# A transformer block with a four-step gated FFN on one core: tail placed in the engines' written-out orders, one step's gates moved to the maxima banks, the last step by halves of tokens, batch 1 loaded on ScalarE's queue

## The chip, the core and the metric

The kernel runs on one core of one Trainium2 chip. A core has TensorE (PE), VectorE (DVE), ScalarE (ACT), GpSimd (POOL) and SyncE (SP); each works through its own list of instructions in order, and semaphores tie the lists together. The metric is device time in microseconds (us) of one execution.

## The reference, cut to what matters

Four batches (B = 4) of 512 tokens of width 128, 16 heads of width 8. For each batch:

```python
mod = (_silu(L0_c) @ L0_wmod)            # sa, ca, ga, sb, cb, gb per batch
h = _layernorm(x) * (1 + ca) + sa
x = x + ga * attention(h)                # causal, 16 heads, row maximum taken off, times WO
h = _layernorm(x) * (1 + cb) + sb
# FFN: batch is the *time* axis of a gated recurrence, tokens are its rows
ft = sigmoid(xt @ wf.T + c @ uf.T + bf)
it = sigmoid(xt @ wi.T + c @ ui.T + bi)
gt = tanh(xt @ wc.T + c @ uc.T + bc)
c = ft * c + it * gt                     # four steps, t = 0..3
h = tanh(x @ wo.T + c_final @ uo.T + bo) # needs the state after all four steps
x = x + gb * h
```

So the output of every batch waits for the fourth step of the recurrence, and that waits for the attention of batch 3.

## The kernel before, in words

The 64 (batch, head) pairs are worked in 16 groups of 4 heads (G = 16, group g belongs to batch g // 4). A group's causal score blocks are packed into 10 PSUM tiles of 512 columns (NBANK = 10, `bank_strips`), so there are 160 tiles. Each is computed twice:

- a `max` item: PE computes the scores (L812; L794 for the first group, in fp32) into one of the three banks `ps_max`, and DVE takes the row maxima out of it (L592, two instructions with their read-outs for tiles of two strips). PE may be three tiles ahead of DVE.
- an `exp` item: PE computes the transposed scores, less the maxima, into one of the two banks `ps_exp` (L827), and ACT writes the exponentials into `Pr` (L412). POOL zeroes the blocks on the diagonal (`mask`, L383).

Between the two stands a hand-over per group: POOL splits the maxima into three bf16 parts (`max_parts`, L372 to L375), PE transposes them (`maxT`, L884), ACT copies them (L488) and sends them by DMA (L492) into rows of the stacked operand `Qst`. Only then can the group's `exp` items run. `pv` items (L846, four per group; the first is the longest) multiply the exponentials with the values into `ps_out`. ACT copies `ps_out` to `oT` once per two groups (`out_copy`, L423), PE transposes it (`outT`, L889), DVE divides (`norm`, L576 and L577), PE transposes again (`attnT`, L894), multiplies with WO (`wo`, L900), and DVE adds x (L670). Then the second layer norm (`stat2` L634 and L637, `rstd2` on POOL L334 and L341, `apply2` L646, `lnT2` L756 and L505) and the FFN step of that batch: `gate_f`, `gate_i`, `gate_c` on PE (L906 with the state, L910 with the input, 512 columns each), tanh on ACT (L399), `forget` (L561) and `state` (L566, L569) on DVE. Operands of the score matmuls are three bf16 parts of q and k (`q`, `k`: ACT L478 and DVE L654; `mid_q`, `mid_k` L428; `lo_q`, `lo_k` L659 on DVE for batch 0, L359 on POOL later), spread by DMA into the stacks `Qst` and `Kst` (`load_slots`, L266). Rows of these stacks are first set by POOL (L326) and ACT (`ones_k`, L442); SP waits for both before it copies rows (L285) and starts the loads.

What sets the order is written out: `PE_ORDER`, `ACT_ORDER`, `DVE_ORDER` and `POOL_ORDER` list, per engine, which item comes next. `REPEATS` gives, for some `max` items, how often PE computes the same tile again into the same place. Everything that PE puts into the two banks `ps_shared` takes them in turn (`SHARED_AT`), and an item waits until the one two places before it has been drained.

The tail is not in these orders: after the last item each engine runs a block of code by hand. PE (L913 to L983): `last_outT` in two halves of tokens (L933), the state half of the three gates of step 3 (`gate_with_state`, L921) in the `ps_max` banks, `attn` transposed (L940), times WO (L946), the input part of the output for three pieces (`output_with_input`, L927), the transposed second norm (L955), the gates' input part (L960), the other five pieces (L927), then for each of 8 pieces (half of the tokens, batch) the state part (L977) and, two pieces later, a transpose of the result (L982). ACT (L516 to L538) copies `oT` (L520), `attnT` (L525), `h2T` (L528), takes the gates f and i over all 512 tokens and c by halves (L399), and tanh of each piece (L538). DVE (L681 to L734) divides (L689, L691), adds x and takes the statistics (L699, L703, L706), normalises (L712), updates the state, and for each piece multiplies (L727) and adds (L733). POOL takes the two roots (L390, L391). SP stores each piece (L307).

Of the kernel before, what the change touches and what calls it, by code (L numbers as in the profile page):

```python
# [38 lines left out]
REPEATS = {10: 2, 11: 2, 12: 1, 13: 1, 21: 1, 22: 2, 23: 2, 24: 2, 25: 2, 26: 2, 27: 2, 28: 2, 29: 1, 30: 1, 31: 1, 32: 1,  # L39
           38: 1, 39: 1, 40: 1, 41: 1, 42: 1, 60: 2, 61: 2, 62: 2, 63: 2, 81: 1}  # L40
# [19 lines left out]
max exp lnT1 exp max*2 exp max k exp max*2 exp max exp pv max*2 exp*2 maxT pv max*2 exp pv*2 max*2 exp*2 max q max exp*2 max  # L60
exp max*2 maxT exp*2 max pv exp max exp max pv exp max pv*2 max exp max exp*2 max*2 exp v max exp*2 max*2 pv exp max exp
max*2 maxT pv exp max exp outT max*2 exp max exp pv*2 exp max exp max maxT c0 max exp max exp pv exp*2 max*3 pv exp*2 attnT
pv exp max pv max*2 exp*2 outT max exp max maxT exp outT max*2 exp*2 max pv exp max exp max pv exp max*2 exp pv exp max exp
max pv max exp maxT wo max exp max exp pv max exp*2 max pv exp max*2 exp pv exp max exp pv max*2 exp*2 max v maxT exp*2 pv*2
max exp*2 max attnT exp max*2 exp pv max exp pv exp max*2 exp outT exp max exp wo maxT exp*2 max pv exp max*2 exp pv*2 exp pv
exp max*2 exp max lnT2 outT exp max exp gate_c max*2 exp*2 max pv exp max exp max maxT pv*2 exp*2 gate_f pv max exp max exp
# [55 lines left out]
def adaln_block(nc, x, wfirst, wqkv, WO, ffn, biases, c, wmod, out):  # L122
    ctx = ExitStack()
    with ctx:
# [889 lines left out]
```

## Time and profile before

| | us |
|---|---|
| runs before: median of 3 (lowest, highest) | 201.52 (200.41, 202.09) |
| the profiled execution's own time | 199.95 |
| its span, first to last instruction | 198.2 |
| outside the span | 1.75 |
| TensorE's granted clock, mean | 1.000 |

Times below are us from the start of the span. A timeline row gives start, length (of all merged instructions), engine, line, operation, out<-in, shapes and count; in brackets stands the idle time of the engine before it and what ended it. The chain of waits is followed back from the last instruction. Spans of matmuls are modelled and overlap, so PE's busy time overstates its work; the chain's rows, which do not overlap, show what one item takes.

### The profile page before, as it was taken

What the parts mean: (1) busy time and instruction counts of PE and PEld (TensorE: products, weight loads), DVE (VectorE), ACT (ScalarE), POOL (GpSimd) and SP (SyncE); (2) the same over time, 40 slices, a digit from 0 to 9 for tenths busy, and PEclk for the clock granted to TensorE, in tenths of its full rate; (3) what the DMA queues carried; (4) which work ended last, traced back from release to release, by engine and by line L of the source; (5) the groups of instructions that cost most, each with busy time, mean ns of one, the idle gap of its engine ahead of it and who ended that gap; (6) DMA issues with size and microseconds to landing.
All of it is one profiled execution on the core that took longest, in us unless ns stands there. A gap on an engine that the chain in (4) does not pass through costs nothing.

```text
span 198.2 us, 4503 instructions
## 1 busy us (share of the span) xinstructions
PE 182.0 (92%) x1457; PEld 86.9 (44%) x1458; DVE 165.8 (84%) x682; ACT 130.5 (66%) x260; POOL 83.4 (42%) x201
## 2 busy tenths in 40 slices
PE   6899979988999999989999999999999899968993
PEld 6745345424333442324344344344343334346871
DVE  2689999999999999999999999999899163146374
ACT  4454166858787768588769779888879577230551
POOL 5640106586153845167336346264562645004000
PEclk9999999999999999999999999999999999999999
DMA  5814273222000222200023220000000000000016
GB/s 156 215 44 156 96 225 85 92 83 87 6 0 12 70 82 96 85 2 0 6 81 107 85 69 3 2 2 6 2 2 3 4 0 3 0 0 2 0 29 186
DMA packets 14176, 10.83 MB, mean 55 GB/s; under 512 B 3068, under 2 KB 13820, under 8 KB 14076
## 3 DMA queue, kind: packets, MB, share of 16 engines
q1 hardware_dynamic: 12552, 9.94, 16.5%
q10 hardware_dynamic: 1600, 0.59, 1.2%
q8 instruction: 12, 0.20, 0.4%
q14 instruction: 12, 0.10, 0.2%
HBM read 2.36 MB, written 1.05 MB: 17 GB/s over the span
## 4 chain that ended last, share of the span: by engine, by line
PE 50%; DVE 32%; ACT 6%; issue 5%; POOL 2%; DMA 1%; ACTq 1%; POOLq 0%; DVEq 0%
DVE ps_max L592 19%; PE ps_out L846 10%; PE ps_max L812 9%; PE ps_exp L827 8%; ACT Pr L412 4%; DVE negm L592 4%; PE ps_shared L910 3%; PE ps_shared L906 3%; PE ps_max L794 3%; DVE z_sb L646 2%; PE ps_shared L875 2%; PE ps_shared L880 2%; DMA x_sb<-in_x 1%; PE ps_max L960 1%; PE ps_shared L756 1%
## 5 line engine op out<-in xcount | busy, mean ns | idle before, releaser
L592 DVE CUSTOM_DVE_ANT_0 ps_max<-ps_max,mask 128x512 f32<-128x512 f32 (+3 forms) x256 | 116.3, 523 | 1.9 <-PE ps_max L812 1.7
L412 ACT ACTIVATE Pr<-ps_exp 128x512 f32<-128x512 f32 x160 | 88.3, 599 | 26.8 <-PE ps_exp L827 25.8
L383 POOL TENSOR_SCALAR_AFFINE_SELECT Pr<-Pr 128x256 f32<-128x256 f32 (+1 forms) x96 | 44.6, 495 | 42.9 <-ACT Pr L412 40.0
L812 PE MATMUL ps_max<-Kst,Qst 64*128 64x384 bf16 (+3 forms) x300 | 53.3, 300 | 3.3 <-DVE negm L592 2.8
L827 PE MATMUL ps_exp<-Qst,Kst 64*128 64x128 bf16 (+3 forms) x256 | 49.9, 300 | 2.6 <-ACT Pr L412 2.1
L846 PE MATMUL ps_out<-Pr,Vst 128*18 128x128 f32 (+3 forms) x512 | 43.8, 437 | 0.3 <-issue 0.3
L592 DVE DVE_READ_ACCUMULATOR2_ANT negm<- 128x1 f32 x256 | 35.4, 138 | 0.0
L827 PEld LDWEIGHTS ps_exp<-Qst,Kst 64*128 64x128 bf16 x256 | 15.9, 94 | 34.1 <-ACT Pr L412 23.6
L812 PEld LDWEIGHTS ps_max<-Kst,Qst 64*128 64x128 bf16 x300 | 19.2, 94 | 24.2 <-DVE negm L592 15.9
L372 POOL CAST mparts<-negm 128x16 bf16<-128x16 f32 x16 | 3.5, 218 | 33.5 <-DVE negm L592 33.5
L846 PEld LDWEIGHTS ps_out<-Pr,Vst 128*18 128x18 f32 x512 | 10.2, 96 | 16.2 <-issue 14.3
L561 DVE SCALAR_TENSOR_TENSOR fc<-gates,state 128x512 f32<-128x512 f32 x4 | 3.0, 748 | 11.0 <-ACT gates L399 11.0
L478 ACT ACTIVATE parts_sb<-ps_shared 128x512 bf16<-128x512 f32 x8 | 4.8, 599 | 11.1 <-PE ps_shared L875 10.2
L646 DVE TENSOR_SCALAR z_sb<-x_sb,meanvar,rstd 128x128 f32<-128x128 f32 x28 | 9.3, 394 | 2.8 <-POOL rstd L341 2.8
L910 PE MATMUL ps_shared<-h2T,ffn_wT 128*128 128x512 f32 x18 | 9.4, 602 | 0.2 <-ACT h2T L505 0.2
L634 DVE BATCH_NORM_STATS2 stats<-x_sb 128x6 f32<-128x128 f32 x28 | 6.1, 276 | 3.7 <-DMA x_sb<-in_x 3.7
L875 PE MATMUL ps_shared<-hT,w_qkv 128*128 128x512 f32 x16 | 8.8, 632 | 0.2 <-DVE rem L654 0.2
L794 PE MATMUL ps_max<-k_first,q_first 32*128 32x512 f32 (+3 forms) x32 | 8.0, 464 | 0.1
L341 POOL TENSOR_TENSOR rstd<-rstd,m_half 128x4 f32<-128x4 f32 x7 | 7.3, 1047 | 0.6
L359 POOL TENSOR_TENSOR parts_sb<-rem,parts_sb 128x512 bf16<-128x512 f32 x6 | 6.9, 1155 | 0.2 <-ACT parts_sb L428 0.2
L762 PE MATMUL ps_out<-ident 128*128 128x128 f32 x28 | 5.3, 358 | 1.6 <-POOL ident L323 1.6
L906 PE MATMUL ps_shared<-state,ffn_wT 128*128 128x512 f32 x12 | 6.5, 627 | 0.0
(148 smaller groups left out, 213.4 us busy)
## 6 DMA issues: line engine op xcount, KB each, us to landing
Qst<-parts_sb SPq DMA_DIRECT2D x47, 64.0 KB, 2.3
Kst<-parts_sb SPq DMA_DIRECT2D x45, 64.0 KB, 2.1
out<-Pr SPq DMA_DIRECT2D x8, 128.0 KB, 2.0
x_sb<-in_x SPq DMA_DIRECT2D x3, 256.0 KB, 4.4
ffn_wT<-in_ffn SPq DMA_DIRECT2D x1, 512.0 KB, 3.9
wmod_sb<-in_wmod SPq DMA_DIRECT2D x1, 256.0 KB, 4.2
Qst<-Qst SPq DMA_DIRECT2D x2, 128.0 KB, 2.5
Kst<-Kst SPq DMA_DIRECT2D x2, 128.0 KB, 2.6
```

Of the source, the lines that this page charges most:

```text
L341: nc.gpsimd.tensor_tensor(out=rstd[:, m % 2, 1], in0=rstd[:, m % 2, 0], in1=m_half[:], op=ALU.pow).then_inc(ln_rstd, 1)
L383: last = nc.gpsimd.affine_select(out=blocks, in_=blocks, compare_op=ALU.is_ge, fill=0.0, base=0, pattern=[[0, blocks.shape[1]], [1, P]], c ...
L412: nc.scalar.activation(Pr[:, g % 2, k], ps_exp[n % 2][:], ACT.Exp, scale=SCALE).then_inc(exp_drained, 1)
L592: last = nc.vector.tensor_tensor_reduce(out=pb[:, c0:c0 + w], in0=pb[:, c0:c0 + w], in1=mask[:, S - w:S], scale=-1.0, scalar=-MASKED, op0= ...
L646: nc.vector.tensor_scalar(z_sb[:, m % 2, i], src[:, n, i], meanvar[:, m % 2, i, 0:1], rstd[:, m % 2, 1, i:i + 1], ALU.subtract, ALU.mult). ...
L794: last = nc.tensor.matmul(pb[:, c0:c0 + w], q_first[rows, P * i:P * (i + 1)], k_first[rows, 0:w], start=True, stop=True)
L812: last = nc.tensor.matmul(pb[:, c0:c0 + w], Qst[head_rows(h), b % 2, (h0 + h) // 2, P * i:P * (i + 1)], Kst[head_rows(h), b % 2, (h0 + h) ...
L827: last = nc.tensor.matmul(ps_exp[n % 2][:, c0:c0 + w], Kst[head_rows(h), b % 2, (h0 + h) // 2, P * j:P * (j + 1)], Qst[head_rows(h), b % 2 ...
L846: last = nc.tensor.matmul(ps_out[CW * x:CW * x + 2 * VW, P * j:S], v, Pr[:, g % 2, bk, c0:c0 + S - P * j], start=gg == 0 and j == 0, stop= ...
L875: fills(nc.tensor.matmul(pb[:], w_qkv[:, "qk".index(kind)], hT[:, n % 2], start=True, stop=True))
L906: nc.tensor.matmul(pb[:], ffn_wT[:, 4 + i], state2[:], start=True, stop=False)
L910: fills(nc.tensor.matmul(pb[:], ffn_wT[:, i], h2T[:, n], start=n == 0, stop=True))
```

## The change

1. The tail's items (`last_out`, `last_outT`, `last_norm`, `last_attnT`, `last_wo`, `last_x`, `last_rstd`, `last_z`, `last_lnT`, `gate_s`, `gate_h`, `out_h`, `last_gate`, `last_forget`, `last_state`) become items of the written-out orders. Only the loop over the 8 pieces stays behind them.
2. The gates of batch 2 (`late_i`, `late_f`, `late_c`) go to the `ps_max` banks instead of `ps_shared`. On PE one of them stands before the last four `pv` items and two behind; on ACT all three stand behind the copies of `oT`.
3. Of the last step the gates' state part is one matmul of 512 tokens per gate, and everything from the input part on is by halves of 256 tokens. The output's input part for batches 0 to 2 is one matmul of 512 tokens each. Pieces of the second half share the banks of the first (`ps_h`), and the transposes go to halves of the `ps_max` banks (`turned`), three pieces later instead of two (`LAG`).
4. The load of batch 1's x moves from SP's queue (sixth there) to ACT's queue (third there).
5. All four orders are rewritten. The parts split of the last group's maxima runs on DVE. The order of `wo` of batch 2 on DVE: behind the last `max` item instead of two items before it. At the start, DVE takes `stat1` of batch 1 and `mod` before `apply1` of batch 0, and ACT does `ones_k` behind `lnT1` of batch 0. Other items move by a few places, and `REPEATS` is another set.

```diff
-REPEATS = {10: 2, 11: 2, 12: 1, 13: 1, 21: 1, 22: 2, 23: 2, 24: 2, 25: 2, 26: 2, 27: 2, 28: 2, 29: 1, 30: 1, 31: 1, 32: 1,
-           38: 1, 39: 1, 40: 1, 41: 1, 42: 1, 60: 2, 61: 2, 62: 2, 63: 2, 81: 1}
+REPEATS = {10: 2, 11: 2, 18: 1, 19: 1, 20: 2, 21: 2, 22: 2, 23: 2, 24: 2, 25: 2, 26: 2, 27: 2, 28: 2, 29: 2, 30: 2, 31: 1, 32: 1, 33: 1, 50: 1, 52: 1, 77: 1, 78: 1, 79: 1, 80: 1, 100: 1}
...
 PE_ORDER = order("""
-mod lnT1 mod2 q k0 q0 k max*2 lnT1 max*10 q max*2 maxT max*2 k v max*2 exp max exp max exp max exp v exp max exp max*2 exp
+mod lnT1 mod2 q q0 k0 k max*2 lnT1 max*10 k v max*2 maxT max q max*3 v max exp max exp*2 max exp max exp max*2 exp maxT max
...
-attnT gate_i exp max exp max wo exp*2 pv max exp*2 lnT2 pv exp*2 pv*2 maxT exp*2 gate_f gate_c exp*2 gate_i exp*2 pv exp*2
-lnT2 pv exp*2 outT pv*2 exp*2 gate_c gate_f pv*4 gate_i
+max*2 exp*2 pv exp max*2 exp pv*2 exp max exp max pv lnT2 exp max exp max outT gate_c exp*2 gate_f maxT max exp pv exp max
+exp max pv*3 exp max*2 exp lnT2 attnT exp*2 max*2 gate_i exp max*2 exp wo exp*2 pv exp*2 pv exp maxT pv exp*2 gate_f gate_c
+pv exp*2 lnT2 gate_i exp*2 pv exp*2 pv exp*2 outT exp*2 pv*2 late_i pv*4 late_f last_outT late_c last_outT last_attnT out_h
+last_attnT last_wo out_h last_wo out_h gate_s*2 last_lnT gate_s gate_h last_lnT gate_h*2 out_h gate_h out_h gate_h*2
...
 ACT_ORDER = order("""
-silu ones_k lnT1 q q0 mid_q k mid_k lnT1 diag load q maxT k mid_q v exp*2 mid_k exp*4 maxT exp*8 v exp*3 maxT exp*9 maxT
+silu lnT1 ones_k q q0 mid_q k diag mid_k load lnT1 k v maxT q v exp*3 mid_k exp*3 maxT mid_q exp*11 maxT exp*3 bias exp*6
...
-exp*3 out_copy exp*2 lnT2 exp*2 outT gate_c exp*4 maxT exp*2 gate_f exp*2 attnT exp*2 gate_i exp*4 lnT2 exp*2 maxT exp
-out_copy exp gate_f exp*2 gate_c exp*2 gate_i exp*2 lnT2 exp*2 outT exp*2 gate_f gate_c gate_i
+maxT exp*4 out_copy lnT2 exp*2 outT gate_c exp*3 maxT exp*2 gate_f exp*2 lnT2 exp*2 attnT exp*2 gate_i exp*5 maxT exp*2
+gate_f gate_c out_copy lnT2 exp*4 gate_i exp*6 outT last_out*2 late_i late_f late_c last_attnT*2 last_lnT last_gate last_lnT
+last_gate*5
...
 DVE_ORDER = order("""
-stat1 silu apply1 mod stat1 mod2 q k0 apply1 lo_q k max*2 lo_k max*11 q max*3 k max*17 stat1 max*9 apply1 max*10 q max*5 k
-max*5 stat1 max ga max apply1 max*9 k max*13 q max*21 norm max*25 wo max norm max*9 stat2 max*2 wo max*2 apply2 max*6 norm
-max*2 stat2 max*3 apply2 max wo max*2 forget state forget stat2 apply2 state norm forget state
-""")
+stat1 silu stat1 mod apply1*2 mod2 q k0 lo_q k max*2 lo_k max*10 k max*10 q max*11 stat1 max*7 apply1 max*2 stat1 max*6 q
+max*3 k max*8 apply1 max*3 ga max*14 k max*12 q max*18 norm max*21 norm max*3 wo max*6 stat2 max*6 apply2 max*3 wo max*5
+stat2 max norm max*2 apply2 max*7 wo forget max_parts state stat2 apply2 forget state norm last_norm forget last_norm state
+last_x*2 last_z*2 last_forget last_state last_forget last_state
+""", {"max_parts": G - 1})
...
-rstd1 consts rstd1 v_clear max_parts*2 lo_k lo_q mask*2 max_parts halve_u mask rstd1 mask max_parts mask*2 max_parts mask*2
+rstd1*2 consts v_clear max_parts*2 lo_k mask lo_q max_parts mask*2 rstd1 halve_u mask max_parts rstd1 mask*2 max_parts mask*2
...
-mask*2 max_parts mask*2 max_parts mask*2 max_parts mask rstd2 mask*2 max_parts mask rstd2 mask max_parts mask*2 rstd2 mask*2
+mask*2 max_parts mask*2 max_parts mask*2 rstd2 max_parts mask*3 max_parts rstd2 mask*3 rstd2 mask*3 last_rstd*2
...
+LATE = ("late_f", "late_i", "late_c")
+LAG = 3
...
-        ps_piece = [*ps_exp, ps_out, *ps_half, *ps_max]
+        ps_h = [[*ps_exp, ps_out, ps_half[c]] for c in range(2)]
...
+        def turned(k):
+            return ps_max[k % 3][:, HALVES[k // 3 % 2][0]]
...
-            sp.dma_start(x_sb[:, 1], x[1].rearrange("(i p) d -> p i d", p=P)).then_inc(x_in[1], 16)
...
             act.dma_start(c_cols[:], c).then_inc(c_in, 16)
+            act.dma_start(x_sb[:, 1], x[1].rearrange("(i p) d -> p i d", p=P)).then_inc(x_in[1], 16)
             nc.scalar.preload_act_table(ACT.Exp)
...
+                if kind in LATE:
+                    i = LATE.index(kind)
+                    pe.wait_ge(max_drained, NBANK * G)
+                    pe.wait_ge(state_ready, B - 1)
+                    nc.tensor.matmul(ps_gate[i][:], ffn_wT[:, 4 + i], state2[:], start=True, stop=False)
+                    wait_drained(pe, "lnT2", B - 2)
+                    nc.tensor.matmul(ps_gate[i][:], ffn_wT[:, i], h2T[:, B - 2], start=False, stop=True).then_inc(late_filled[i], 1)
+                    continue
...
+                if kind == "gate_s":
+                    pe.wait_ge(late_drained[n], 1)
+                    pe.wait_ge(state_ready, B)
+                    nc.tensor.matmul(ps_gate[n][:], ffn_wT[:, 4 + n], state2[:], start=True, stop=False, skip_group_check=True)
+                    continue
+                if kind == "gate_h":
+                    c, i = divmod(n, 3)
+                    cols = HALVES[c][0]
+                    pe.wait_ge(last_h2T, c + 1)
+                    if c:
+                        pe.wait_ge(gate_ready, i + 1)
+                    nc.tensor.matmul(ps_gate[i][:, cols], ffn_wT[:, i], h2T[:, B - 1, cols], start=False, stop=True,
+                                     skip_group_check=True).then_inc(gate_filled, 1)
+                    continue
...
+                        nc.tensor.matmul(ps_h[0][n][:], ffn_wT[:, 3], h2T[:, n], start=True, stop=False, skip_group_check=True)
...
+            for k in range(len(pieces) + LAG):
                 if k < len(pieces):
                     c, t = pieces[k]
                     cols = HALVES[c][0]
                     if t == 0:
                         pe.wait_ge(state_ready, B + c + 1)
+                    if c:
+                        pe.wait_ge(h_ready, t + 1)
+                    nc.tensor.matmul(ps_h[c][t][:, cols], ffn_wT[:, 7], state2[:, cols], start=False, stop=True,
+                                     skip_group_check=True).then_inc(h_filled, 1)
+                if k >= LAG:
+                    c, t = pieces[k - LAG]
+                    pe.wait_ge(gate_ready, 6)
+                    if k - LAG >= 3:
+                        pe.wait_ge(y_ready, k - LAG - 2)
+                    pe.wait_ge(hg_ready, k - LAG + 1)
+                    for x, i in enumerate(HALVES[c][1]):
+                        last = nc.tensor.transpose(turned(k - LAG)[:, P * x:P * (x + 1)], hg[:, t, P * i:P * (i + 1)], ident[:])
                     last.then_inc(y_filled, 1)
```

## Rows read from the trace of the kernel before

**Rows 1.** The page: shares of the chain that ended last, by engine.

```profile
PE 50%; DVE 32%; ACT 6%; issue 5%; POOL 2%; DMA 1%; ACTq 1%; POOLq 0%; DVEq 0%
```

**Rows 2.** Windows A:B, length, busy us of PE, PEld, DVE, ACT, POOL, clock, DMA.

```profile
90.00:120.00 30.00, 28.85 (x279) 12.40 (x278) 29.83 (x129) 24.34 (x52) 14.08 (x39) 1.00 0.18 57
```

**Rows 3.** Waits, DVE: who waited for whom, us in total, times, longest.

```profile
DVE ps_max L592 <- PE ps_max L812: 1.7, 5, 0.5
```

**Rows 4.** Timeline where the maxima end.

```profile
149.96 0.68 DVE L670 TENSOR_TENSOR x_sb<-ps_shared,x_sb 128x512 f32<-128x512 f32 x1
...
152.04 0.13 DVE L592 DVE_READ_ACCUMULATOR2_ANT negm<- 128x1 f32 x1
...
154.19 0.22 POOL L375 TENSOR_TENSOR mparts<-mrest,mparts 128x16 bf16<-128x16 f32 x1
...
154.55 0.22 PE L884 MATMUL ps_shared<-ident_b,mparts 128*128 128x128 bf16 x1 [0.94 <-POOL mparts L375]
```

**Rows 5.** Chain of waits, from the last hand-over on: start, length, item.

```profile
157.01 0.86 PE ps_shared L906 x2
...
162.28 0.57 PE ps_exp L827 x3
...
169.85 2.28 PE ps_out L846 x32
172.13 1.05 PE ps_shared L906 x2
...
177.47 0.44 PE ps_shared L940 x4
...
184.04 2.59 PE ps_max L960 x12
186.63 0.86 PE ps_shared L927 x4
```

**Rows 6.** Timeline of the tail.

```profile
166.25 1.08 ACT L412 ACTIVATE Pr<-ps_exp 128x512 f32<-128x512 f32 x2 [0.30 <-PE ps_exp L827]
...
167.41 1.35 POOL L383 TENSOR_SCALAR_AFFINE_SELECT Pr<-Pr 128x512 f32<-128x512 f32 x3 [2.03 <-ACT Pr L412]
...
174.67 0.65 ACT L520 ACTIVATE oT<-ps_out 128x256 f32<-128x256 f32 x2
...
179.33 0.49 DVE L699 TENSOR_TENSOR x_sb<-ps_shared,x_sb 128x128 f32<-128x128 f32 x2 [1.99 <-PE ps_shared L946]
...
181.84 0.60 DVE L712 TENSOR_SCALAR z_sb<-x_sb,meanvar,rstd 128x128 f32<-128x128 f32 x2
...
182.87 0.56 ACT L528 ACTIVATE h2T<-ps_shared,mod 128x256 f32<-128x256 f32 x1 [4.48 <-PE ps_shared L955]
...
188.62 1.03 PE L977 MATMUL ps_exp<-state,ffn_wT 128*128 128x256 f32 x4
...
194.47 1.08 DVE L733 TENSOR_TENSOR Pr<-ps_max,x_sb 128x256 f32<-128x256 f32 x3
```

**Rows 7.** Timeline of the start.

```profile
1.34 0.48 ACTq L403 DMA_DIRECT2D c_cols<-in_c  x1
...
3.21 0.44 SPq L279 DMA_DIRECT2D x_sb<-in_x  x1
...
4.27 1.89 ACT L442 ACTIVATE Kst<-two_ones 128x2048 f32<-128x2048 f32 x1
...
6.36 1.12 DVE L646 TENSOR_SCALAR z_sb<-x_sb,meanvar,rstd 128x128 f32<-128x128 f32 x4 [1.32 <-POOL rstd L341]
...
6.86 1.01 PE L756 MATMUL ps_shared<-ident,z_sb 128*128 128x128 f32 x4 [0.52 <-DVE z_sb L646]
...
7.78 0.87 DVE L634 BATCH_NORM_STATS2 stats<-x_sb 128x6 f32<-128x128 f32 x4 [0.17 <-DMA x_sb<-in_x]
8.69 0.38 DVE L637 BATCH_NORM_AGGREGATE meanvar<-stats 128x2 f32<-128x6 f32 x4
...
14.30 0.69 DVE L592 CUSTOM_DVE_ANT_0 ps_max<-ps_max,mask 128x512 f32<-128x512 f32 x1
```

More of the change, by code:

```diff
@@ L60 @@
[L60 to L64, printed above, removed]
@@ L721, in _ @@
             pieces = [(c, t) for c in range(2) for t in range(B)]
-            for k in range(len(pieces) + 2):
+            for k in range(len(pieces) + LAG):
                 if k < len(pieces):
@@ new lines, in _ @@
+                if kind == "last_attnT":
+                    pe.wait_ge(attn_ready, B)
+                    pe.wait_ge(last_attn, n + 1)
+                    for i in HALVES[n][1]:
+                        last = nc.tensor.transpose(ps_half[n][:, P * i:P * (i + 1)], attn[:, i], ident[:])
+                    last.then_inc(last_attnT, 1)
+                    continue
+                if kind == "last_wo":
+                    pe.wait_ge(last_attnT_copied, n + 1)
+                    for i in HALVES[n][1]:
+                        last = nc.tensor.matmul(ps_half[n][:, P * i:P * (i + 1)], attnT[:, P * i:P * (i + 1)], wo_gated[:, B - 1], start=True, stop=True)
+                    last.then_inc(last_wo, 1)
+                    continue
@@ L885, in _ @@
                                               mparts[:, n % 2], ident_b[:]))
+                elif kind == "last_outT":
+                    pe.wait_ge(out_drained, G // 2 + n)
+                    for i in HALVES[n][1]:
+                        last = nc.tensor.transpose(pb[:, P * i:P * (i + 1)], oT[:, 1, P * i:P * (i + 1)], ident[:])
+                    last.then_inc(last_outT, 1)
                 elif kind == "outT":
@@ L924, in output_with_input @@
-            def output_with_input(k):
-                c, t = pieces[k]
-                cols = HALVES[c][0]
-                nc.tensor.matmul(ps_piece[k][:, cols], ffn_wT[:, 3], h2T[:, t, cols], start=True, stop=False)
-            for c, (_, tiles) in enumerate(HALVES):
-                take_shared(f"last_half{c}", n)
-                pe.wait_ge(out_drained, G // 2 + c)
-                for i in tiles:
-                    last = nc.tensor.transpose(ps_half[c][:, P * i:P * (i + 1)], oT[:, 1, P * i:P * (i + 1)], ident[:])
-                last.then_inc(last_outT, 1)
@@ L935, in _ @@
-            gate_with_state(0)
-            for c, (_, tiles) in enumerate(HALVES):
-                pe.wait_ge(attn_ready, B)
-                pe.wait_ge(last_attn, c + 1)
-                for i in tiles:
-                    last = nc.tensor.transpose(ps_half[c][:, P * i:P * (i + 1)], attn[:, i], ident[:])
-                last.then_inc(last_attnT, 1)
-            gate_with_state(1)
-            for c, (_, tiles) in enumerate(HALVES):
-                pe.wait_ge(last_attnT_copied, c + 1)
-                for i in tiles:
-                    last = nc.tensor.matmul(ps_half[c][:, P * i:P * (i + 1)], attnT[:, P * i:P * (i + 1)], wo_gated[:, n], start=True, stop=True)
-                last.then_inc(last_wo, 1)
@@ L965, in _ @@
-            output_with_input(B - 1)
-            output_with_input(B)
-            for i in range(3):
-                pe.wait_ge(gate_ready, (1, 2, 4)[i])
-                output_with_input(B + 1 + i)
-            for k in range(len(pieces) + 2):
+            for k in range(len(pieces) + LAG):
                 if k < len(pieces):
```

260 lines of the change are left out of this document (143 added, 117 removed).

## The prediction

> **What bounds the kernel now.** I read the page's chain first: half of it lies on PE and a third on DVE [rows 1]. That average hides two regimes, so I read the windows next. In the middle DVE is busy 29.83 of 30 us [rows 2], and over the whole span DVE waited for a score tile only five times, 1.7 us in all [rows 3]. So from the first maxima (14.30) [rows 7] to the last (152.17) [rows 4] the time is DVE's own list, 137.9 us. From there PE takes over. The parts reach PE at 154.55 [rows 4]; then PE works through gates, exponentials and products until the last `pv` ends at 172.13 [rows 5]; the tail follows, with the state-and-output matmuls from 188.62, DVE's last addition at 195.55 [rows 6], and 2.65 us of stores to 198.2. The forecast is therefore a sum of four stretches: start, DVE's list, hand-over to last `pv`, tail. I make it against the profiled execution (span 198.2, 199.95 with the 1.75 around it), and carry the difference to the median of the runs, 201.52.
>
> **PE's prices.** 512 fp32 columns cost 0.86, so a gate (state and input) costs 1.72, 256 columns 0.43; an `exp` tile costs 0.57 / 3 = 0.19 or a little more, say 0.22; four `pv` of a group 2.28; four transposes 0.44, and the eight instructions of `wo` twice that, 0.9; the last gates' input part 2.59, four instructions of an output piece 0.86, thus 0.43 a piece [rows 5].
>
> **The tail, from the end of the last `pv`.** Before, it takes 188.62 - 172.13 = 16.5 us to the first state-and-output matmul [rows 5, 6]. PE's work in it: one gate 1.72, `last_outT` 0.44, state halves 3 x 0.86 = 2.6, `attn` transposed 0.44, `wo` 0.9, eight pieces 3.44, norm transposed 0.44, gates' input 2.6: 12.5 us. So 4.0 us of PE are idle, and the rows show where. ACT copies `oT` only at 174.67, behind that one gate, though `pv` ended at 172.13. Later the chain x (179.33), statistics, root, z (181.84), h2T (182.87) has little to hide behind [rows 6].
>
> After, ACT copies `oT` at once (two halves, 0.65) while PE does `late_f`; then `late_c`, the transposes, and the 0.86 pieces of output fill the gaps. Work grows by one gate, since one of the three stands before the last `pv` and not two: 12.5 + 1.7 = 14.2. I walked it, taking P for the end of `pv`: `late_f` to P + 1.7, first `outT` half 1.9, `late_c` 3.7, first `attnT` half 4.1, piece 5.0, first `wo` half 5.6, piece, second `wo` half 6.9, piece 7.8, two state parts 9.5. Beside it DVE: the state of step 2 needs `late_c` drained (P + 4.6) and two operations, so 6.1; from x over statistics and root to z it takes 2.5, as before (179.33 to 181.84 [rows 6]): z at 8.6, 0.9 before PE is free for it. h2T takes ACT 0.56 to 10.5, and the first gate half can start at 10.6, just when PE has ended the third state part. All else runs to 14.2 with no slack to speak of: the first half's new state is ready at 14.05. I allow 0.2 for misses: 14.4. By PE's work alone it cannot be under 14.2; if half of the old idle time comes back it is 16.2.
>
> The eight pieces: before 188.62 to 195.55 = 6.9 us [rows 6]. PE's work is 8 x (0.43 + 0.22) = 5.2, plus filling and draining. With three matmuls ahead instead of two the start no longer waits; by PE 3 x 0.43 + 5 x 0.65 = 4.5 to the last state part, then tanh, product, transpose, sum, some 1.7: 6.2. The new waits (`h_ready` of the same bank, `gate_ready` 6, `y_ready` three back) fall behind work that is done by then. Range 5.8 to 7.0. The stores stay at 2.65.
> Tail and pieces: 14.4 + 6.2 + 2.65 = 23.25 against 198.2 - 172.13 = 26.07, a gain of 2.8 (0 to 3.4).
>
> **From the hand-over to the last `pv`.** Before 172.13 - 154.55 = 17.6 [rows 4, 5]. After there are two paths. ACT: PE does one `pv`, two `exp`, two gates, the last `pv`, two `exp` and `lnT2` in 5.8, plus its latency 6.05; ACT has `lnT2` (0.8) ahead of the last ten exponentials (10 x 0.54 = 5.4) and a gate (0.7) among them, to 12.9 (both taken from the 0.54 of 512 columns and the 0.56 of 256 columns with scale and bias [rows 6]); the mask 1.35 [rows 6], to 14.4. PE: the last two `pv` of group 14 follow the last `exp` tile at about 13.2, then `late_i` 1.72, to 14.9. Then 2.28: 17.2, and I take 17.3. Gain 0.3 (-0.7 to 1.0). One thing is late here if z of batch 2 is late: POOL has `rstd2` of batch 2 ahead of the mask of group 14, but that mask is wanted only 2.7 us after it is done.
>
> **The parts split on DVE.** Before, POOL ends it 154.41 - 152.17 = 2.24 after the last maximum [rows 4]. After, DVE does `wo` and `forget` (0.6 to 0.7 each, 512 columns like L670 [rows 4]) first and then four small operations. No row shows these on DVE; its read-out of 0.13 [rows 4], four times and without any wait, makes 0.5 the low end, POOL's 2.2 the high one. I take 0.8, near the read-out, for DVE's operations of few columns have fixed cost: ready 2.1 after the last maximum. Gain 0.1 (-1.4 to 0.4).
>
> **DVE's list.** Ahead of the last maximum stand the same items, but for `wo` of batch 2: 0.6 of its 0.68 goes out [rows 4], for its neighbours overlap it a little. Against that, PE now has `gate_i` (1.72) two tiles before the end and, nearer the start, k and v (0.86 each) right behind tile 11; DVE reaches its remainder of k one tile sooner than before. Three banks cover about 2.1 us, PE needs 2.4 with the repeats and ACT's copy, so 0.3 is lost there; in other places the stalls move but the total of 1.7 [rows 3] stays. Net gain 0.3 (-1.2 to 0.8). The other `REPEATS` are PE time where PE waits for DVE anyway.
>
> **The start.** DVE now takes `stat1` of batch 1 and `mod` ahead of `apply1` of batch 0. Before, z started at 6.36 while x of batch 1 landed only at 7.7 (issued at 3.21; the statistics waited for it until 7.78) [rows 7]. After, it is issued behind ACT's second load, at 1.87 instead of 3.21 [rows 7], 1.34 sooner. Landing at best 2.1 sooner, since less data is ahead of it, 5.6; at worst 6.4. I take 6.05. Then statistics 0.87 + 0.38 and `mod` 0.2: z at 7.55, 1.2 later than 6.36 (0.8 to 1.6). Everything up to the first score tile hangs on z: `lnT1`, h, q, k. Nothing hides it; it is carried to the first maximum, from which on DVE is the bound. What DVE saves there, 1.0 for the second `apply1` [rows 7], is worth 0.1, since DVE waits for ACT's part of k at that point. `ones_k` (1.89 on ACT) now stands behind h: q's first part slips by another 0.3, hidden by PE's own queue, but SP's row copies wait for it, and with them the stack loads. Its end slips from 6.16 to some 10.6, of which I count 4.4 less the time that SP then waited for q's parts anyway: about 2 us later landings. Tile 10 is the first that needs them, and the ten tiles before it take DVE 7 us or more (a strip of 512 columns is 0.69, and some tiles have two strips), so I take nothing; up to 1 us if the landings are later. Loss of the start: 1.1 (0.7 to 2.5).
>
> What a page of the Trainium skill says bears on that landing. In "DMA: Bandwidth & Descriptors", section "Issuing engines are not separate DMA queues", transfers started by several engines interleave on the same 16 DMA engines, and starting them elsewhere saves only issue time. By this rule the landing would be 7.7 - 1.34 = 6.4 and the loss at the start 1.5, against the change by 0.35 us more.
>
> **Sum.** -2.8 - 0.3 - 0.1 - 0.3 + 1.1 = -2.4; 0.1 back for rounding of stalls: -2.3. Span 195.9; to the median: 201.5 - 2.3 = 199.2 us.
>
> **Rivals.**
> A, likeliest (0.50): the tail gains about 3 and the start gives a good 1 back: 199.2, its own range 198.2 to 200.3.
> B (0.17): x of batch 1 lands by 5.0, or the walk of the tail is too careful; the start costs nothing: 201.5 - 3.7 = 197.8. For it: at 1.87 only the first three transfers are ahead. Against: two queues share the data engines.
> C (0.26): the tail's idle time returns in other places. The walk has no slack at the first gate half and at the state, and every fp32 item of 0.86 that stands before a ready short one adds its length. With 16.2 instead of 14.4: -0.5, 201.0.
> D (0.07), the other side: PE's clock falls at the start. PE idled 0.52 us before its transposes of z at 6.86 [rows 7]; now it idles 1.7. If the clock goes from 2.4 to 1.2 GHz there, PE's work from there to the first tile (four projections of 0.86 and nearly 2 us of short items) takes up to twice as long, +5: 201.5 - 2.3 + 5 = 204.2. It decides from the point where that idle time is enough to lower the clock. Against it: the granted clock is 1.00 in the window shown [rows 2] and 1.000 over the span, though PE idled over 1 us between the gate that ended at about 173.9 and the copies of 174.67 [rows 5, 6].
> The Trainium skill ("TensorE: Matmul & The Clock Gate", section "What's actually happening") has the gate close to half speed after PE has been idle and open after it has been busy; its price here would be the one worked out for D.
>
> **How the numbers follow.** A measurement of this kernel tells about 1% (2 us) from no change: the bound is 199.5. Faster by more: most of A (0.40) and B (0.17), a little of C (0.03): 0.60. Slower by more than 1%: D and a start at its worst with C, 0.07. Between: 0.33. Range: A's and B's inner part and C up to its centre, 197.3 to 201.3.
>
> **What would show it.** Right: z of batch 0 starts near 7.5 behind the statistics of batch 1; the last maximum ends near 153; `oT` is copied within 0.3 of the last `pv`; 14.4 us from there to the first state-and-output matmul with PE idle for less than 0.5; pieces in 6.2. Wrong: z before 7.0 (B); PE gaps in the tail of over 1.5 us in all (C); a granted clock below 1.00 before 14 (D); waits of DVE for score tiles well over 1.7 us in all, above all at tile 10 (stack loads) and near the end (gates).

## The result and the profile after

| | before | after |
|---|---|---|
| median of 20 runs (lowest, highest), us | 201.73 (199.90, 203.94) | 202.84 (201.54, 205.41) |
| ratio after / before, 95% interval | | 1.0082 [1.0056, 1.0108] |
| the profiled execution's own time | 199.95 | 204.22 |
| its span | 198.2 | 202.5 |
| granted clock, mean | 1.000 | 0.982 |

The kernel became 0.8% slower; 199.2 had been forecast. The two profiled executions lie further apart (4.3 us) than the medians (1.1). The profiled run of before was one of those without any fall of the clock; of 55 other runs of that kernel with a clock on record 22 show 0.991, with spans 1.7 us longer (last section), and 13 of the 20 times above are of the longer kind (201.5 or more, none between 200.5 and 201.5). So the median of before most likely holds one such fall, and the changed kernel lies further behind a run of before without it than 0.8%. And the profiled run of after has a single long store issue, worth 1.4 us.

First the page of after: the clock in 40 slices of 5.06 us, and the chain by engine.

```profile
PEclk9957999999999999999999999999999999999999
...
PE 53%; DVE 28%; ACT 7%; DMA 5%; issue 3%; ACTq 1%; DVEq 0%
```

The third and fourth slice stand at 5 and 7. DVE's share of the chain fell from 32 to 28% [rows 1] and DMA's rose from 1 to 5%: the time went into the start. Its timeline:

```profile
1.85 0.46 ACTq L411 DMA_DIRECT2D x_sb<-in_x  x1
...
7.80 0.87 DVE L649 BATCH_NORM_STATS2 stats<-x_sb 128x6 f32<-128x128 f32 x4 [2.55 <-DMA x_sb<-in_x]
...
9.12 1.11 DVE L661 TENSOR_SCALAR z_sb<-x_sb,meanvar,rstd 128x128 f32<-128x128 f32 x4
...
9.60 1.01 PE L792 MATMUL ps_shared<-ident,z_sb 128*128 128x128 f32 x4 [2.12 <-DVE z_sb L661]
...
20.08 0.69 DVE L607 CUSTOM_DVE_ANT_0 ps_max<-ps_max,mask 128x512 f32<-128x512 f32 x1
```

The load was issued 1.36 us sooner than before, but the statistics that wait for it begin at 7.80; before, at 7.78 [rows 7]. So DVE stood 2.55 us ahead of them, z came at 9.12 instead of 6.36, and PE idled 2.12 us. Then four matmuls of the first projections, which took 1.72 us of before's chain, take 3.16 in the chain of after (start, length, item). The row of before, then those of after:

```profile
10.19 1.72 PE ps_exp L776 x4
```

```profile
1.85 5.93 DMA x_sb<-in_x
...
14.79 3.16 PE ps_exp L812 x4
...
174.59 2.28 PE ps_out L882 x32
176.87 1.06 PE ps_max L894 x2
...
196.01 0.32 DVE Pr L763
196.34 0.33 DVE Pr L769
196.67 0.32 DVE Pr L763
```

The lower rows show the last `pv` ending at 176.87 with the next gate right behind it, and the pieces held by DVE, which alternates two operations. Why the projections took so long, the windows of after say (columns as in [rows 2]):

```profile
9.00:10.00 1.00, 0.40 (x2) 0.28 (x2) 1.00 (x8) 0.00 (x0) 0.74 (x2) 1.00 0.00 0
10.00:11.00 1.00, 1.00 (x8) 0.86 (x7) 0.57 (x3) 0.35 (x1) 0.94 (x3) 0.86 0.00 0
11.00:12.00 1.00, 1.00 (x6) 1.00 (x6) 0.96 (x5) 1.00 (x2) 0.93 (x3) 0.50 0.00 0
...
17.00:18.00 1.00, 1.00 (x3) 0.53 (x2) 0.02 (x1) 0.65 (x2) 0.00 (x0) 0.72 0.40 116
18.00:19.00 1.00, 0.98 (x6) 0.21 (x8) 1.00 (x2) 0.16 (x1) 0.00 (x0) 1.00 0.25 81
```

The clock falls to its lower level, 1.2 GHz, at 10.7, after the idle stretch, though PE is busy again by then, and comes back only near 17.6: seven of the microseconds that lead to the first tile ran at half speed. The first maximum stands at 20.08 instead of 14.30.

The end of the maxima and the tail, in the same timeline:

```profile
156.63 0.14 DVE L607 DVE_READ_ACCUMULATOR2_ANT negm<- 128x1 f32 x1
...
157.84 0.17 DVE L708 CAST mparts<-negm 128x16 bf16<-128x16 f32 x1
...
158.93 0.32 DVE L711 TENSOR_TENSOR mparts<-mrest,mparts 128x16 bf16<-128x16 f32 x1
...
159.40 0.22 PE L978 MATMUL ps_shared<-ident_b,mparts 128*128 128x128 bf16 x1
...
176.94 0.66 ACT L473 ACTIVATE oT<-ps_out 128x256 f32<-128x256 f32 x2 [3.80 <-PE ps_out L882]
...
191.22 1.03 PE L1022 MATMUL ps_exp<-state,ffn_wT 128*128 128x256 f32 x4
...
196.90 1.41 DVE L769 TENSOR_TENSOR Pr<-ps_max,x_sb 128x256 f32<-128x256 f32 x4
```

Against the marks of before [rows 4 to 7] that gives, by stretch (us, profiled executions; the sum is 4.3, the difference of the spans):

| stretch | before | after | change | forecast |
|---|---|---|---|---|
| start, to the first maximum | 14.30 | 20.08 | +5.78 | +1.1 |
| DVE's list, to the last read-out | 137.87 | 136.69 | -1.18 | -0.3 |
| last read-out to PE's transpose of the parts | 2.38 | 2.63 | +0.25 | -0.1 |
| that transpose to the last `pv` | 17.58 | 17.47 | -0.11 | -0.3 |
| last `pv` to the first state-and-output matmul | 16.49 | 14.35 | -2.14 | -2.1 |
| the eight pieces | 6.93 | 7.09 | +0.16 | -0.7 |
| stores | 2.65 | 4.19 | +1.54 | 0 |

One group of DMA issues makes the last row: the page's source row of the stores (lowest, median and highest issue in ns).

```profile
L314 SPq DMA_DIRECT2D out<-Pr x8: 372/384/1800, 194.4 to 200.1; - x8
```

### The profile page after: what moved, and what is told of

Its sections match the earlier page's. It is cut to its first block, busy times and chain, and to the rows that moved or that the text cites. A ratio compares the mean times of both kernels' runs of the same rounds, so it can differ in the third digit from the quotient of the medians.

```text
span 202.5 us, 4503 instructions
## 1 busy us (share of the span) xinstructions
PE 187.0 (92%) x1443; PEld 87.7 (43%) x1444; DVE 167.4 (83%) x687; ACT 132.1 (65%) x262; POOL 81.3 (40%) x197
## 4 chain that ended last, share of the span: by engine, by line
PE 53%; DVE 28%; ACT 7%; DMA 5%; issue 3%; ACTq 1%; DVEq 0%
DVE ps_max L607 18%; PE ps_out L882 11%; PE ps_exp L863 8%; PE ps_max L848 7%; ACT Pr L420 5%; DVE negm L607 3%; DMA x_sb<-in_x 3%; PE ps_shared L969 3%; PE ps_max L830 3%; PE ps_shared L1009 2%; DMA Qst<-mrow 2%; PE ps_exp L812 2%; PE ps_max L894 1%; PE ps_shared L1005 1%; PE ps_shared L792 1%
## 5 line engine op out<-in xcount | busy, mean ns | idle before, releaser
L863 PE MATMUL ps_exp<-Qst,Kst 64*128 64x256 bf16 (+3 forms) x256 | 52.1, 300 | 3.8 <-ACT Pr L420 2.4
L848 PE MATMUL ps_max<-Kst,Qst 64*128 64x128 bf16 (+3 forms) x298 | 54.4, 301 | 1.0 <-DVE negm L607 0.9
L882 PE MATMUL ps_out<-Pr,Vst 128*18 128x128 f32 (+3 forms) x512 | 44.4, 437 | 0.3 <-issue 0.3
L607 DVE DVE_READ_ACCUMULATOR2_ANT negm<- 128x1 f32 x256 | 36.1, 141 | 0.0
L863 PEld LDWEIGHTS ps_exp<-Qst,Kst 64*128 64x128 bf16 x256 | 16.5, 94 | 33.6 <-ACT Pr L420 28.2
L379 POOL CAST mparts<-negm 128x16 bf16<-128x16 f32 x15 | 3.0, 198 | 37.2 <-DVE negm L607 37.2
L507 ACT ACTIVATE hT<-ps_shared,mod 128x512 f32<-128x512 f32 x4 | 3.1, 777 | 10.0 <-PE ps_shared L792 6.2
L798 PE MATMUL ps_out<-ident 128*128 128x128 f32 x28 | 6.7, 424 | 1.6 <-POOL ident L330 1.6
L669 DVE TENSOR_TENSOR rem<-ps_shared,parts_sb 128x512 f32<-128x512 f32 x8 | 5.5, 687 | 2.4 <-ACT parts_sb L512 2.4
L581 DVE SCALAR_TENSOR_TENSOR ig<-gates 128x512 f32<-128x512 f32 (+1 forms) x5 | 2.9, 582 | 5.4 <-ACT gates L406 5.4
```

The lines of the kernel that those rows point to most:

```text
L607: last = nc.vector.tensor_tensor_reduce(out=pb[:, c0:c0 + w], in0=pb[:, c0:c0 + w], in1=mask[:, S - w:S], scale=-1.0, scalar=-MASKED, op0= ...
L798: nc.tensor.transpose(ps_out[:, 0:P], ident[:], ident[:])
L848: last = nc.tensor.matmul(pb[:, c0:c0 + w], Qst[head_rows(h), b % 2, (h0 + h) // 2, P * i:P * (i + 1)], Kst[head_rows(h), b % 2, (h0 + h) ...
L863: last = nc.tensor.matmul(ps_exp[n % 2][:, c0:c0 + w], Kst[head_rows(h), b % 2, (h0 + h) // 2, P * j:P * (j + 1)], Qst[head_rows(h), b % 2 ...
L882: last = nc.tensor.matmul(ps_out[CW * x:CW * x + 2 * VW, P * j:S], v, Pr[:, g % 2, bk, c0:c0 + S - P * j], start=gg == 0 and j == 0, stop= ...
```

## The experiments

All are timed against the kernel before on the same chip. "e4" and the like are short for the labels.

**Is it z, or something else in the start?** e1 alone gives DVE its old start back.

```diff
 DVE_ORDER = order("""
-stat1 silu stat1 mod apply1*2 mod2 q k0 lo_q k max*2
+stat1 silu apply1 mod stat1 mod2 q k0 apply1 lo_q k max*2
```

> The changed kernel, with one part undone: at the start VectorE's order is the old one again (apply1 of batch 0, then mod, stat1 of batch 1, mod2, q, k0, apply1 of batch 1). Theory 1 (the start is the whole loss, z waits for x of batch 1 and the clock falls in the idle time behind it): z starts near 6.4 instead of 9.12, the granted clock stays 1.00, the first maximum comes near 14.5 to 15 instead of 20.08, time about 5 us below the changed kernel, 197.8 us, ratio to before 0.98. Rival (the start gives it back later, since the stack loads or ones_k bound the first tiles anyway): the first maximum moves, but the end of the list of maxima does not move by more than 2 us; time 201.

Measured 198.3, ratio 0.9854 [0.9795, 0.9914]. z at 6.26, clock 1 at the start:

```profile
6.26 1.12 DVE L661 TENSOR_SCALAR z_sb<-x_sb,meanvar,rstd 128x128 f32<-128x128 f32 x4 [0.81 <-POOL rstd L348]
...
15.00 0.68 DVE L607 CUSTOM_DVE_ANT_0 ps_max<-ps_max,mask 128x512 f32<-128x512 f32 x1
```

The last read-out ends at 151.12, 5.65 us sooner than in the changed kernel, so the list does not give the start back. DVE's order there alone is worth 2.3% against the changed kernel. The first maximum is still 0.7 later than before, though z is 0.1 sooner: something else in the changed start (`ones_k` behind `lnT1`, `q0` ahead of `k0`) costs that much when z is early; which of them was not tested.

**Wait or clock?** e2 leaves the wait, and lets PE fill it with `keep_running`.

```diff
-WARM = {"first": 19, "lnT1": 4, "hT": 5}
+WARM = {"first": 19, "lnT1": 20, "hT": 5}
```

> The changed kernel with 20 instead of 4 transposes of the unit matrix on TensorE ahead of the transposes of z, so that TensorE is busy while z waits. z still waits for x of batch 1 (9.1). Theory 1 says that the wait (2.8 us) and the fallen clock (about 3 us) are two separate costs: the granted clock stays 1.00, the first maximum comes near 17.2, time 3 us below the changed kernel, 200.0. Rival (the first maximum is late because of ones_k, the row copies or the order on ScalarE, and the clock only fell beside it): the first maximum stays near 19.5 to 20, time 202.5.

Measured 200.46, ratio 0.9954 [0.9914, 0.9994].

```profile
8.88 1.11 DVE L661 TENSOR_SCALAR z_sb<-x_sb,meanvar,rstd 128x128 f32<-128x128 f32 x4
...
11.00:12.00 1.00, 1.00 (x8) 0.81 (x8) 1.00 (x7) 1.00 (x2) 0.93 (x3) 1.00 0.00 0
...
16.49 0.69 DVE L607 CUSTOM_DVE_ANT_0 ps_max<-ps_max,mask 128x512 f32<-128x512 f32 x1
```

z is still late, yet the first maximum comes at 16.49 and the clock stays at 1.00 until the list has begun. So of the 5.8 us, the late z and the other moved items make 16.49 - 14.30 = 2.2 and the clock 20.08 - 16.49 = 3.6 in this pair of profiles. As z came 0.24 sooner in e2, counting from z is stricter: 20.08 - 9.12 = 10.96 us to the first maximum against 16.49 - 8.88 = 7.61, so 3.35 is the clock's. In the medians the clock is worth 202.84 - 200.46 = 2.4; e2's profile shows another fall, at the windows 100 to 110 in the middle of the list (0.79 and 0.87), and its list is 0.7 longer than that of the changed kernel, which accounts for part of the difference.

**Did the queue matter?** e3 puts the load of batch 1 back on SP's queue, sixth, with all else as in the changed kernel.

> The changed kernel with the load of batch 1 back on SyncE's queue, sixth there. Theory 1: the load landed at 7.8 from either queue (7.78 in the kernel before, 7.80 in the changed one), because the bytes ahead of it set it and not the queue: statistics of batch 1 at 7.7 to 7.9, time that of the changed kernel within 0.5 us. Rival (ScalarE's queue itself was the slow part or the fast part): statistics earlier than 7.3 or later than 8.3 and the time moves with them by as much.

Measured 203.29, ratio 1.0104 [1.0065, 1.0142].

```profile
7.53 0.87 DVE L649 BATCH_NORM_STATS2 stats<-x_sb 128x6 f32<-128x128 f32 x4 [2.37 <-DMA x_sb<-in_x]
```

Issued later and on the other queue, the load lands no later: 7.53 against 7.80. The move to ACT's queue bought nothing. The likely reason is that the data engines are nearly full until then (their share in the windows from 3 to 7 us of the changed kernel: 1.04, 0.62, 1.11, 0.84), but no run takes the other loads away, so that is not shown.

**Everything but the start.** e4 has the old first items of all four orders, and the load on SP's queue.

> The changed kernel with the whole old start: the first items of all four orders up to the first score tile, and the load of batch 1 on SyncE's queue. What is left is the new order of the middle, REPEATS and the new tail. Theory 1: first maximum at 14.3, end of the maxima about 1 us earlier than before (151.1), tail 2.2 us shorter up to the first state-and-output matmul, some of it given back in the pieces: time 198.6 us, 3 us below the kernel before. Rival (the tail's gain is given back behind it, in the pieces and the stores): time within 1 us of the kernel before, 200.8 to 201.7.

Measured 197.83, ratio 0.9842 [0.9778, 0.9905].

```profile
14.52 0.69 DVE L607 CUSTOM_DVE_ANT_0 ps_max<-ps_max,mask 128x512 f32<-128x512 f32 x1
...
150.52 0.14 DVE L607 DVE_READ_ACCUMULATOR2_ANT negm<- 128x1 f32 x1
...
185.11 1.03 PE L1022 MATMUL ps_exp<-state,ffn_wT 128*128 128x256 f32 x4
...
190.79 1.41 DVE L769 TENSOR_TENSOR Pr<-ps_max,x_sb 128x256 f32<-128x256 f32 x4
```

First maximum 14.52, last read-out to 150.66, last `pv` 170.76, then again 14.35 to the state, 7.09 for the pieces, and 195.1 in all. The rest of the change is worth 1.6%; the start took that back and 0.8% more. The next four start from e4.

**The parts split.** e5 puts it back on POOL, ahead of the mask of the last group but one.

```diff
-wo forget max_parts state stat2
+wo forget state stat2
...
-rstd2 mask*3 rstd2 mask*3 last_rstd*2
+rstd2 mask*2 max_parts mask rstd2 mask*3 last_rstd*2
```

> The version with the old start, and the parts split of the last group's maxima back on GpSimd, ahead of its mask item 28. On VectorE the split stood behind wo and forget and ended 2.6 us after the last maximum (before, on GpSimd: 2.24). Theory (the split on VectorE is a small loss): maxT starts 2.4 us after the last maximum instead of 2.7, and the second norm of batch 2 comes 1.4 us sooner on VectorE; time 0.3 to 0.6 us less, 197.4. Rival (GpSimd is busy with a mask, or nothing hangs on it): no change or up to 0.5 us more.

Measured 198.02, ratio 0.9857 [0.9787, 0.9927]: not to be told from e4 by the medians. The timeline of e5, and the last `pv` in its chain:

```profile
151.93 0.14 DVE L607 DVE_READ_ACCUMULATOR2_ANT negm<- 128x1 f32 x1
...
154.52 0.23 PE L978 MATMUL ps_shared<-ident_b,mparts 128*128 128x128 bf16 x1
...
169.50 2.28 PE ps_out L882 x32
```

PE gets the parts 2.45 us behind the last read-out instead of 2.62, and from there to the last `pv` it is 17.26 instead of 17.48. Together 19.71 against 20.10, and e11 has the same 19.71: the split on DVE costs 0.4 us, too little for these medians. The profiled run had a fall of the clock at the start that e4's had not (last section).

**The hand-over to the tail.** e6 puts ACT's copies of `oT` behind the second late gate.

```diff
-exp*6 outT last_out*2 late_i late_f late_c last_attnT*2
+exp*6 outT late_i late_f last_out*2 late_c last_attnT*2
```

> The version with the old start, with ScalarE's copies of oT behind the second late gate instead of ahead of both. Theory (the tail is bound by TensorE without slack, and the early copies are what closed its gap): the copies end some 1.8 us later, TensorE stands still 0.9 to 1.2 us behind late_f, and the whole of that reaches the end: 199.0 us. Rival (there is slack in the tail, so that TensorE catches up): less than 0.3 us of it reaches the end, 197.9.

Measured 200.22, ratio 0.998 [0.9936, 1.0024].

```profile
173.42 0.69 ACT L407 ACTIVATE gates<-ps_max,half_bias 128x512 f32<-128x512 f32 x1 [3.51 <-PE ps_max L896]
...
174.00 0.65 ACT L473 ACTIVATE oT<-ps_out 128x256 f32<-128x256 f32 x2
...
174.52 0.41 PE L983 MATMUL ps_shared<-ident,oT 128*128 128x128 f32 x2 [1.14 <-ACT oT L473]
...
187.15 1.03 PE L1022 MATMUL ps_exp<-state,ffn_wT 128*128 128x256 f32 x4
```

PE waits 1.14 for the copies, and from the last `pv` (171.46) to the state it is 15.69 instead of 14.35: nothing behind takes the delay up, as a walk without slack has it. The median moved by 2.4 though, more than those 1.34. In the profiles, whose spans differ by 3.2, the rest is elsewhere: the list is 0.9 longer (DVE waited 2.0 us for tiles instead of 1.1) and the stores are 1.2 longer, one issue of them long. Among all its runs the clocks go from 0.983 to 0.999 where e4's are 0.995 and more. So the size of the step is taken from the 1.34.

**The repeated tiles.** e7 has `REPEATS = {}`.

> The version with the old start, without any repeated score tile on TensorE. Theory (the repeats only fill time in which TensorE waits for VectorE, and hold its clock): TensorE's busy time falls by some 7 us; without a fall of the clock the time is the same within 0.5 us, 197.8. Rival (the clock falls where the repeats stood, around 25 to 45 us): granted clock below 1.00 there, and the time is longer by 1 us or more.

Measured 198.81, ratio 0.9865 [0.9817, 0.9912]. The page's clock row, the window 30 to 35, and DVE's wait for tiles:

```profile
PEclk9999995557999999999999999999999999999999
```

```profile
30.00:35.00 5.00, 4.62 (x20) 1.75 (x20) 4.06 (x16) 3.90 (x8) 3.30 (x8) 0.50 0.20 45
```

```profile
DVE ps_max L607 <- PE ps_max L848: 4.0, 5, 1.6
```

Without the repeated tiles PE's clock halves for some 16 us (30 to 46), DVE then waits 4.0 us for tiles instead of 1.1 in e4, and the list is 2.5 longer in the profile. So the repeats hold the clock. Whether they pay is less sure: the medians are 1.0 apart with overlapping intervals, and four of e7's ten runs, with mean clocks of 0.971 to 0.973, have spans of 194.9 to 195.5, where e4 has 195.1 to 196.6.

**The pieces.** e8 leaves `gb` out: PE transposes the tanh directly, and DVE keeps one operation for each piece.

> The version with the old start, with VectorE's multiplication of each piece by gb left out (TensorE transposes tanh itself, so the output lacks that factor). Theory (the pieces are bound by VectorE, two operations and 0.65 us for each of 8, which the prediction missed by taking TensorE's 0.65): from the first state-and-output matmul to the last addition 5.5 to 6.0 us instead of 7.1, time 1.0 to 1.5 us less, 196.6. Rival (the pieces are bound by TensorE or by the wait for the second half's gates): 6.6 us or more, time less by 0.5 at most.

Measured 197.33, ratio 0.9833 [0.9748, 0.9917]. The timeline of e8 in the pieces:

```profile
191.34 0.42 DVE L767 TENSOR_TENSOR Pr<-ps_max,x_sb 128x256 f32<-128x256 f32 x1 [0.23 <-PE ps_max L1029]
...
191.99 1.42 DVE L767 TENSOR_TENSOR Pr<-ps_max,x_sb 128x256 f32<-128x256 f32 x4 [0.23 <-PE ps_max L1029]
```

With the product, DVE alternates 0.32 + 0.33 = 0.65 a piece without a gap (the last rows of the chain of after). Without it DVE waits for PE 0.23 a piece, and PE's 0.43 + 0.22 is the same 0.65. From the first state matmul (187.24) to the last addition (193.41) it takes 6.17 instead of 7.09, which lies between what the theory and the rival had asked for: the two engines were level, and what the product adds is fill and drain. The median is only 0.5 below e4's, with overlapping intervals, so the 0.9 rests on the profiles.

**The same copies in the kernel before.** e9 is the kernel before, with the last `gate_i` on ACT behind the copies of `oT`.

> The kernel before, with one thing changed in its tail: ScalarE takes gate i of batch 2 behind the two copies of oT instead of ahead of them. Theory (the late copies were only one of the four places where TensorE stood still, and behind them the chain over x, statistics and z sets the pace): the copies come at 172.4 instead of 174.7, the first state-and-output matmul 0.8 to 1.5 us sooner, time 1.0 us below the kernel before. Rival (the copies are the head of the chain that sets the whole tail): it comes 2.2 us sooner and all of that reaches the end, 2.2 us.

Measured 201.79, ratio 1.0006 [0.9964, 1.0049].

The row of before that it is compared with, then those of e9:

```profile
176.14 0.25 DVE L689 RECIPROCAL recip<-ps_shared 128x16 f32<-128x16 f32 x1
```

```profile
172.43 0.66 ACT L520 ACTIVATE oT<-ps_out 128x256 f32<-128x256 f32 x2 [1.04 <-PE ps_out L849]
...
175.76 0.69 DVE L572 SCALAR_TENSOR_TENSOR state<-fc,ig 128x512 f32<-128x512 f32 x1
...
176.37 0.25 DVE L692 RECIPROCAL recip<-ps_shared 128x16 f32<-128x16 f32 x1
```

The copies come 2.2 sooner, and the division that waits for them is at 176.37, 4.0 behind the last `pv` as it was (176.14 and 172.13 before, 176.37 and 172.37 here): on DVE it stands behind the state of step 2, which waits for the gate now taken last. Early copies alone gain nothing: its two runs with a clock of 1.000 have spans of 198.1 and 198.5, and those of before with 0.996 or more 198.0 to 198.8. In the new tail the state comes behind the division, so there the early copies can be used. And in this run the clock fell in the tail:

```profile
176.00:178.00 2.00, 1.40 (x5) 1.09 (x6) 1.50 (x7) 0.00 (x0) 0.00 (x0) 0.78 0.00 0
178.00:180.00 2.00, 2.00 (x8) 1.82 (x7) 0.00 (x0) 0.77 (x2) 0.00 (x0) 0.50 0.00 0
```

**How much is needed ahead of `lnT1`?** e10 is e4 with none of the four `keep_running` matmuls there.

```diff
-WARM = {"first": 19, "lnT1": 4, "hT": 5}
+WARM = {"first": 19, "lnT1": 0, "hT": 5}
```

> The version with the old start, without the 4 transposes of the unit matrix ahead of the transposes of z, so that TensorE stands still for about 1 us there instead of 0 to 0.5. Theory (the clock at the start hangs on how busy TensorE was in the microseconds ahead, and the kernel sits close to the edge: 6 of 18 runs of the kernel before in the last call had a mean clock of 0.991 and were 1.8 us longer): more of its runs have a mean clock of 0.991 or less than of the version with them (1 of 4), median 199.0 or more. Rival (an idle time of 1 us does nothing, only the changed kernel's 2.1 us did): clock as with the transposes, time 197.8.

Measured 199.27, ratio 0.9883 [0.982, 0.9945]; its clock stood at 0.50 between 9 and 12, with the first maximum at 16.06 instead of 14.52:

```profile
8.00:9.00 1.00, 1.00 (x11) 1.00 (x11) 0.96 (x10) 0.75 (x1) 0.93 (x3) 0.93 0.98 221
9.00:10.00 1.00, 1.00 (x5) 0.93 (x4) 0.90 (x6) 0.00 (x0) 0.92 (x3) 0.50 0.75 172
```

That is the profiled run. Of the four runs two have a mean clock of 0.991 or less, but so have two of the four of e5, which keeps the matmuls, and none of e4. So these runs do not show that the four matmuls are needed, or that they are enough.

**The best of these.** e11 is e5 with eight there.

> The version with the old start, the parts split on GpSimd, and 8 instead of 4 transposes of the unit matrix ahead of the transposes of z. Theory (they fill the idle time there, 0.3 to 0.5 us, and keep the clock from falling between 8 and 13 us): no run with a mean clock below 0.995, time 197.6 to 198.0, where the profiled run with 4 of them had 0.991 and a first maximum 1.3 us later. Rival (the small matmuls of mod and the waits behind them let the clock fall anyway, and 4 more transposes push z's own by 0.3 us): clock of 0.991 in some runs, time 198.3.

Measured 197.5, ratio 0.9814 [0.9772, 0.9856], clock 0.996 to 1.000 in all six runs. It is 1.9% faster than the kernel before and 0.9814 / 1.0082 = 2.7% faster than the changed one; against e4 the intervals overlap. That eight are enough is six runs without a fall, no more.

## Why the prediction was wrong

The step that failed is "The start", by itself: +1.1 forecast, +5.8 in the profile. Two things in it were wrong.

The landing. I took 6.05 for x of batch 1, reckoning that less data would be ahead of a load that is issued sooner. It was used at 7.80, as before. The page "DMA: Bandwidth & Descriptors" of the Trainium skill, section "Issuing engines are not separate DMA queues", says that starting a transfer from another engine does not give it data engines of its own. The trace agrees and goes further: my estimate by that rule kept the 1.34 us of the earlier issue as a gain, and not even that came (7.80 in the changed kernel, 7.53 in e3 from SP's queue). z then came 2.76 later, not 1.2, and e2, with z 2.5 later and the clock held, has the first maximum 2.2 us later. This alone would have left the change about level instead of 0.8% slower: e2 is at 0.995, with an interval up to 0.9994, against the 0.988 that was forecast.

The clock. Rival D described what happened, with place (PE idle ahead of its transposes of z), price (+5; 3.6 in the profiles, 2.4 in the medians) and sign, and I gave it 0.07. The argument against it failed: that PE had idled over 1 us in the tail with the clock at 1.00 was one run of a kernel that shows a lower clock in nearly half of its runs (26 of 55), and e9's profile, of nearly the same tail, shows it falling behind just such idle stretches (0.56 and 1.10 us). That a fall is absent from one profile excludes nothing. "What would show it" had the right test, a clock below 1.00 before 14.

The other steps. The walk of the tail was right: 14.35 against 14.4, the same in e4, with PE busy in the whole of it (before, it waited 2.7 us there), and e6 shows that it has no slack. From the hand-over to the last `pv` it was 17.5 against 17.3, a gain of 0.1 where I had 0.3. The parts split was mis-sized: DVE's four operations took 1.4 us (157.84 to 159.25), not 0.8, 0.35 each in the mean and not a read-out's 0.13; so it is a loss of 0.25 where a gain of 0.1 was forecast, and e5 shows POOL's split to be 0.4 better up to the last `pv`. The pieces were mis-sized: 7.1 instead of 6.2. I had priced them by PE's pair alone, and DVE needs the same 0.65 with one more hand-over behind it; e8 has 6.17. DVE's list gained more than the 0.3 forecast: 1.2 in the changed kernel and, from 14.52 to the last read-out's end at 150.66, 1.7 in e4. Waits for tiles fell from 1.7 [rows 3] to 1.1 there, where they had been forecast to stay, and `wo` went out of the list as forecast (0.6). DVE's 16 z operations were busy for 4.9 us in e4 and for 5.9 before (367 ns each instead of 433), and why they were shorter I have not tested; its 256 read-outs went the other way, by 0.8 in sum.

Without the start, the terms gave -2.3 - 1.1 = -3.4, thus 198.1. e4, which is that kernel but for the load's queue, stands at 0.9842, or 198.3 of the median that the forecast used, and its span is 195.1 against 198.2, both at clock 1.000. The sum of the other steps held, but by luck: its errors cancel (in e4: list -1.4, pieces +0.9, split and hand-over +0.5, stores +0.25).

## What to carry to other kernels

Before an item that waits for a load is put ahead of the one that starts the chain, take the load's landing from the trace, and count it as unmoved by an earlier issue until a trace shows otherwise. Then ask what PE does meanwhile: here a z that came 2.5 to 2.8 us later cost 2.2 us by itself and 2.4 to 3.6 more through PE's clock, and sixteen more idle matmuls took that part away. And read the granted clock of all timed runs, not of the profiled one alone, before arguing that an idle stretch is harmless.

## What the runs showed of the hardware

The kernel before has two speeds. Of its 55 runs beside the experiments, 29 show a mean clock of 0.996 to 1.000 and spans of 198.0 to 198.8; 22 show 0.991 and 199.8 to 200.7; three show 0.983 and 201.8 to 202.1, and one stands far off (0.843, 210.0). One fall is thus worth some 1.7 us, not much less than the 2.3 that I forecast for the whole change. Where it lies in those runs is not known, as none of them was profiled; e9, nearly the same kernel, has it in the tail. The changed kernel's twenty runs all stand at 0.989 or below.

A short idle stretch can go with a fall or without one. e4 to e8, e10 and e11 have the same start but for `keep_running`. In the window 6 to 7 PE was idle for less than 0.1 us in the profiles of e4, e6, e7 and e11, and the clock stayed at 1.00 up to the first maximum; it was idle 0.27 us in e5's, 0.36 in e8's and 0.84 in e10's, and these three stood at 0.50 from about 9 to 12.3, 1.4 to 1.6 us dearer at the first maximum. Yet before idled 0.52 in the same window without a fall. So idle time there does not decide it by itself; what does was not settled. The Trainium skill ("TensorE: Matmul & The Clock Gate", section "What's actually happening") has the gate fall back once PE has been idle; that agrees with 2.12 us of idle time and a fall at about 10.7 here. The fall can show well after PE has begun to work again, so that it looks as if it came in busy time: 1.1 us after in the changed kernel and about 1.9 in e5, e8 and e10, but at once in e3.

A store's DMA issue on SP, some 0.38 us in the median, took 1.0 to 2.1 us once among the eight of the changed kernel, of e1, e6, e8 and e11, and never in the profiles of e2 to e5, e7 and e10. From the last addition to the end it is 3.8 to 4.5 us in the five and 2.8 to 2.9 in the others.
